# Four-head attention: five pieces of work moved to other slots of a query tile

## What was changed

The query copies of ScalarE stand behind the second pair of exponents and no longer at the tile's start. The queries are turned behind slot 8 (6 before), the maxima behind slot 14 (11), the output rows behind slot 11 (14), VectorE reads the turned output rows behind its reduction of slot 11 (14), and it splits the queries behind that of slot 6 (3). ScalarE's copy of the turned maxima stands ahead of the exponents of its pair and no longer behind them.

```diff
-QUERY_SLOT = 6
-TURN_SLOT = 11
-ROWS_SLOT = 14
-OUT_SLOT = 14
-SPLIT_SLOT = 3
+QUERY_SLOT = 8
+TURN_SLOT = 14
+ROWS_SLOT = 11
+OUT_SLOT = 11
+SPLIT_SLOT = 6
+COPY_PAIR = 1
 OSTEPS = 2
 SUM_PAIR = 2
...
             def shared_tile(i, parity, first=False, more=True):
-                if still(i, 2):
-                    query_tile(i + 2, parity)
                 for k in range(PAIRS):
                     if k == SUM_PAIR and not first:
                         sums(i - 1)
                     if k == QUERY_SLOT // 2 and still(i, 2):
                         queries(i + 2, parity)
+                    if k == TURN_SLOT // 2 and more:
+                        maxima(i + 1, 1 - parity)
                     probabilities(i, 2 * k, first)
                     probabilities(i, 2 * k + 1, first)
-                    if k == TURN_SLOT // 2 and more:
-                        maxima(i + 1, 1 - parity)
+                    if k == COPY_PAIR and still(i, 2):
+                        query_tile(i + 2, parity)
                     if k == 6 and 0 <= i - HALVES_TILE < ES:
                         expert_halves(i - HALVES_TILE)
```

## The program it belongs to

```python
nx = _rmsnorm(X, g1)
Q = (nx @ Wq.T).reshape(B, S, H, dk).transpose(0, 2, 1, 3)   # H = 4, dk = 32
Kc = nx @ Wkc.T
Vc = nx @ Wvc.T
scores = jnp.einsum('bhsd,btd->bhst', Q, Kc) * scale
attn = jax.nn.softmax(scores, axis=-1)
out = jnp.einsum('bhst,btd->bhsd', attn, Vc)
```

## Baseline

| what | value |
|---|---|
| time, median of 3 | 647.2 us (646.72 to 652.05) |
| the profiled execution: its time, its span | 651.97 us, 649.9 us |
| TensorE (PE) busy | 599.5 us, 92% |
| VectorE (DVE) busy | 484.7 us, 75% |
| GpSimd (POOL) busy | 358.0 us, 55% |
| ScalarE (ACT) busy | 350.8 us, 54% |
| TensorE on the chain that ended last | 71% |
| VectorE on the chain that ended last | 12% |

### Profiler output for the unedited kernel

How to read it: one execution, slowest core, us unless ns; L and a number is a source line. 1 busy time by engine, 2 the same in 40 slices (tenths; PEclk the granted TensorE clock), 3 DMA queues, 4 the chain that set the end, 5 groups by cost and what they waited for, 6 DMA issues and landing times.

```text
span 649.9 us, 12627 instructions
## 1 busy us (share of the span) xinstructions
PE 599.5 (92%) x4528; PEld 403.7 (62%) x4529; DVE 484.7 (75%) x1140; ACT 350.8 (54%) x710; POOL 358.0 (55%) x377
## 2 busy tenths in 40 slices
PE   4888899899989898969999999999999999999996
PEld 2566799767755565545555555555555543788885
DVE  5757344449968787698777788878887875698986
ACT  2645455436755445525766666766676665433221
POOL 6606500177547442706788887888787778415221
PEclk9989999999999999998999999999999997999999
DMA  9801122110000000000000000000000000000101
GB/s 289 345 2 42 58 66 65 36 54 10 0 2 2 2 3 2 3 2 1 1 1 1 1 2 1 1 1 2 1 1 2 1 2 1 1 2 1 34 0 33
DMA packets 16616, 17.33 MB, mean 27 GB/s; under 512 B 1712, under 2 KB 15024, under 8 KB 16176
## 3 DMA queue, kind: packets, MB, share of 16 engines
q1 hardware_dynamic: 15536, 14.49, 6.7%
q0 software_dynamic: 1024, 2.10, 1.0%
HBM read 11.34 MB, written 5.24 MB: 26 GB/s over the span
## 4 chain that ended last, share of the span: by engine, by line
PE 71%; DVE 12%; POOL 6%; ACT 4%; issue 4%; DMA 3%; SPq 0%; DVEq 0%; ACTq 0%; POOLq 0%
PE ps L2060 14%; PE ps L2050 10%; PE ps L2040 8%; PE ps L2188 5%; DVE region L1092 3%; PE ps L1770 3%; PE ps L1863 3%; PE ps L1753 3%; PE ps L2178 2%; PE ps L2180 2%; PE ps L2179 2%; POOL slots_in L626 2%; DMA region<-slots_in 2%; PE ps L1853 2%; PE ps L1687 1%
## 5 line engine op out<-in xcount | busy, mean ns | idle before, releaser
L1092 DVE TENSOR_REDUCE region<-ps 128x1 f32<-128x512 f32 x256 | 160.6, 681 | 38.6 <-PE ps L2040 38.1
L1543 ACT ACTIVATE region<-ps 128x512 f32<-128x512 f32 x256 | 138.1, 600 | 60.3 <-PE ps L2050 60.3
L773 POOL TENSOR_TENSOR region<-region 128x512 f32<-128x512 f32 x80 | 108.9, 1364 | 42.4 <-ACT region L1543 38.5
L2050 PE MATMUL ps<-qmr,kr 98*128 98x512 f32 x256 | 112.0, 441 | 2.6 <-ACT region L1543 1.8
L2040 PE MATMUL ps<-kr,qmr 96*128 96x512 f32 x256 | 103.0, 411 | 2.0 <-DVE region L1092 1.2
L2060 PE MATMUL ps<-region 128*32 128x512 f32 x512 | 94.2, 615 | 0.0
L2067 PE MATMUL ps<-region,ones 128*32 128x512 f32 x192 | 94.0, 612 | 0.0
L778 POOL TENSOR_TENSOR region<-region 128x512 f32<-128x512 f32 x64 | 82.0, 1282 | 11.8 <-ACT region L1543 8.0
L2050 PEld LDWEIGHTS ps<-qmr,kr 98*128 98x128 f32 x256 | 48.9, 192 | 54.3 <-issue 28.6
L2040 PEld LDWEIGHTS ps<-kr,qmr 96*128 96x128 f32 x256 | 49.1, 193 | 15.5 <-DVE region L1092 9.0
L1647 ACT ACTIVATE region<-ps 128x512 f32<-128x512 f32 x36 | 21.5, 598 | 56.8 <-PE ps L2180 56.8
(11 more groups left out here) (283 smaller groups left out, 1203.8 us busy)
## 6 DMA issues: line engine op xcount, KB each, us to landing
region<-in_w SPq DMA_DIRECT2D x2, 2048.0 KB, 12.9
slots_in<-zeros SPq DMA_DIRECT2D x1, 1536.0 KB, 9.0
region<-slots_in SPq DMA_DIRECT2D x6, 256.0 KB, 2.8
slots_out<-og SPq DMA_DIRECT2D x6, 256.0 KB, 2.4
e<-in_e SPq DMA_DIRECT2D x1, 1152.0 KB, 15.4
x<-in_x SPq DMA_DIRECT2D x4, 256.0 KB, 3.8
out<-y SPq DMA_DIRECT2D x3, 256.0 KB, 2.3
e<-in_e SPq DMA_DIRECT2D x1, 576.0 KB, 16.3
```

Of the source, the lines that this page charges most:

```text
L773: ins = pool.tensor_tensor(o, held(tiles[0]), held(tiles[1]), ALU.add)
L1092: dve.tensor_reduce(mxp[:, u // HM, u % HM:u % HM + 1], bank(b), AX.X, ALU.max).then_inc(mx_read, 1)
L1543: act.activation(pm[:, t // 2, t % 2 * HM * P:(t % 2 + 1) * HM * P], bank(SCORE_BANKS[n % 3]), ACT.Exp, scale=SCM).then_inc(p_whole, 1)
L2050: pe.matmul(bank(SCORE_BANKS[n % 3]), kr[0:M_ROWS, t * P:(t + 1) * P], qr[0:M_ROWS, parity, :], start=True, stop=True).then_inc(st_filled, 1)
```

## Expected

TensorE, busy nine tenths or more, was taken as the bound in the sixteen-tile stage. Stalls less gains came to 0.1 to 0.4 us more a tile, times 14: 1.5 to 5.5 us; predicted 650.5 us, range 644.5 to 656.

## On the chip

Slower: a run takes 3.5% more time than it did.

The changed kernel takes 672.89 us (median of 10 runs, 668.12 to 679.14) against 649.52 us before (median of 10, 646.53 to 652.1). The ratio is 1.0351, with a 95% interval of 1.0308 to 1.0393: slower by about 23 us. The profiled execution has a span of 672.5 us, 22.6 us more than before. One new line near line 73 of the file moves all behind it by one: L1131 of before is L1132 here, L2017 is L2018.

What follows compares the result with a forecast made beforehand.

Steps and rivals of the forecast that it cites:

- Which wait is new: At the queries' turn behind slot 8, TensorE arrives at 2.45 us but waits for VectorE's split, ready at 3.3 us.
- The length of the split: VectorE's split behind slot 6's reduction takes 0.71 us in the mean, or some 0.4 us without GpSimd summing beside it.
- The stall: TensorE's wait at the turn behind slot 8: about 0.85 us, or 0.55 us if no GpSimd summing runs beside the split.
- The gains: Per tile: the 0.25 us wait at slot 4 goes; turned copies beneath a weighing take perhaps 0.2 us off ScalarE waits.
- The strongest way to the other side: Stall hidden: VectorE fresh at slot 4, next weighing finds probabilities and sums ready; gains of 14 x 0.3 us give 643 us.

## Review

### Why the prediction was wrong

The cause of the slowdown: the queries are turned behind slot 8 and wait there for VectorE's split, which the change put behind the reduction of slot 6. TensorE, which had stood with next to no gap, waits for it in 14 tiles. With the split alone back at slot 3 the kernel takes 651.02 us instead of 672.89, and with only these two moves made in the kernel before it takes 670.75. Most of the wait comes from GpSimd: in ten of the 14 tiles the split runs into a sum of GpSimd and takes 1.4 us instead of 0.28. With these sums cut to 32 of 512 columns the new order takes 653.17 us and the old one 647.13, so that 6.0 us of the 23 us between the orders are left.

- **Which wait is new: right.** The prediction named it from the program order and the timeline, and put TensorE's arrival at 2.45 us after the start of slot 4, and the end of slot 6's reduction at 2.6 us. In the tile of the changed kernel around 445 us, whose slot 4 starts at 442.72, they are 2.45 and 2.66. The 2.45 is in part luck: the prediction took off a wait of 0.25 us that had cost TensorE nothing (see the gains), and left out 0.25 us that TensorE lost where it went from the turn to the products (0.09) and from them to the weighing (0.16).
- **The length of the split: the step that failed.** The prediction took 0.71 us, the mean of the group from 300 to 540 us of the kernel before, or 0.4 us without GpSimd beside it, for which it had no row. The mean mixes two kinds. Of the 16 splits of the kernel before, the shortest takes 278 ns, the median one 281 ns and the longest 1414 ns; in that stretch eight take 0.28 us and five 1.40, each of these where a sum of GpSimd had started 0.02 to 0.04 us ahead. At slot 3 that did not matter, as even the long ones ended 0.3 us before TensorE turned. At slot 6 GpSimd is summing in twelve of 14 tiles, so the long one is the rule. With 1.41 us the prediction's own sum gives 2.6 + 1.4 - 2.45 = 1.55 us, and the trace shows 1.64. The stall was put at 0.55 to 0.85 us a tile. It came to 1.39 in the mean: 17.2 us of idle time over 14 tiles, plus 0.165 us each, as the idle time is reckoned from the modelled end of the product in front (0.40 us after its start, where products follow each other by 0.235).
- **The gains: wrong.** The prediction took 0.45 us a tile, 6.3 us in all, off for VectorE being free at slot 4 and for ScalarE's copies lying beneath the weighing. It read both from waits of the weight loads, which run beside the products. In the tile that it read, the load that waited 0.25 us for VectorE belongs to the product at 445.95, and that one started 0.24 us after the one in front, on the usual beat of 0.235:

```profile
445.71 0.40 PE L2050 MATMUL ps<-qmr,kr 98*128 98x512 f32 x1
445.92 0.19 PEld L2040 LDWEIGHTS ps<-kr,qmr 96*128 96x128 f32 x1 [0.25 <-DVE region L1092]
...
445.95 0.47 PE L2040 MATMUL ps<-kr,qmr 96*128 96x512 f32 x1
```

The products themselves waited far less in the kernel before, from 300 to 530 us (total us, times, longest), so there was little to gain:

```profile
PE ps L2040 <- DVE region L1092: 1.2, 3, 0.5
PE ps L2017 <- DVE xn L1146: 1.1, 2, 0.5
PE ps L2040 <- ACT region L1543: 0.3, 1, 0.3
```

With the split back at slot 3 and all the rest of the change in place, the kernel is at 1.0036 times the one before: no gain from the copies' places. With only the split and the turn of the queries moved, VectorE is free at slot 4, and the stage grew by what the stalls and the clock account for: no gain there either.
- **The strongest way to the other side: did not happen.** It had the weighing behind the turn make up for the stall and the time fall to 643 us (with gains of 0.3 us a tile, where the forecast took 0.45). TensorE had no spare time there. The turns of two tiles in a row lie 17.55 us apart (319.91 to 337.46) where they lay 15.87 apart before (316.89 to 332.76): 1.68 us, as much as the turn's whole delay of 1.64.
- **What no term stood for:** the granted clock, with up to 2.5 us over the whole execution, and about 3.7 us in the 13 tiles that stay with the split put back. The 14 x 1.39 us of stalls and the clock's 2.5 come to 22.0 us, against 22.6 us between the two spans, but that they meet so closely is in part luck. From the first turn of the queries to the last, 13 tiles, the time grew by 24.1 us: 17.9 are the stalls in them, 3.4 the clock, and 2.8 are left; outside this stretch it fell by 1.5. Why the clock was low for longer was not tested: with only the split and the turn of the queries moved, TensorE stood idle 15.0 us ahead of the turns and the mean granted clock was 0.981, against 0.980 before.

The Trainium skill, page "SBUF — State Buffer", section "SBUF: two separate sides", has a rule that bears on the split: VectorE with two SBUF inputs and GpSimd share one pair of ports, an exclusive lock that the first to start holds for the whole instruction while the other fully blocks. The trace agrees in the main. Splits that meet a sum end 0.15 us after that sum, though they take 0.28 us alone, so that 0.13 us of their own time falls into the wait. VectorE's reductions, which read PSUM, have a mean of 681 ns in both kernels, and the 72 that lie wholly within a sum from 300 to 540 us of the changed kernel have the same median of 680 ns as the 9 that touch none. Which of two comes first is not the whole answer: in nine of the ten long splits the profile has the split start in the last 0.05 us of one sum and within 0.01 us of the next, and it waited for that next one too. So close a meeting can end either way: with only the split and the turn moved, two splits that started so took 0.28 us, and the sum beside them 1.40 instead of 1.26.

### What to carry to other kernels

Before an instruction of VectorE with two SBUF operands is moved to where another engine waits for it, look at what GpSimd does at that moment, and price it with its longest duration, not with the mean. A minimum, median and maximum that lie far apart are two cases, and the new place decides which one holds. A producer should stand so far ahead of its consumer that even the long case is done: with the change in place but the split at slot 3, it was ready 1.7 us or more before its turn and cost TensorE nothing there; at slot 6, two slots ahead of the turn, it cost 22 us. Read what a wait costs TensorE from the starts of its products: the idle time of a weight load can be free. And look for the semaphore in the program where a wait is put down to "issue".

### What the runs showed of the hardware

- Both engines can be the one held up. In the kernel before, VectorE's last sum of 512 columns started 0.07 us ahead of a sum of GpSimd: it took 0.68 us, and GpSimd's took 1.75 where others take 1.28. In the changed kernel the sum of GpSimd started 0.32 us ahead, and VectorE's took 1.51:

```profile
312.66 0.68 DVE L1109 TENSOR_TENSOR region<-region 128x512 f32<-128x512 f32 x1
312.73 1.75 POOL L773 TENSOR_TENSOR region<-region 128x512 f32<-128x512 f32 x1 [1.42 <-ACT region L1543]
```

```profile
312.78 1.28 POOL L774 TENSOR_TENSOR region<-region 128x512 f32<-128x512 f32 x1 [1.17 <-ACT region L1544]
313.10 1.51 DVE L1110 TENSOR_TENSOR region<-region 128x512 f32<-128x512 f32 x1
```

- With the split alone put back this sum was long in 14 of 16 tiles, and the kernel was still within 0.4% of the one before: an instruction that takes over twice as long costs little where hardly anyone waits for it.
- In the changed kernel the length of one small instruction of VectorE (0.28, 0.83 or 1.4 us) shows again in TensorE's idle time, which is longer by 0.06 to 0.07 us in every one of 14 tiles.
